# A two-layer tower: the first layer's experts on rows sorted by expert, and the work between the attentions as one step list

## What was changed

The first layer's experts now run on sorted rows: each batch of 1,024 tokens gets 3,072 slots (16 tiles of hits and 8 for the padding of each expert to whole tiles), worked off as 12 pairs of 128-row tiles. ScalarE scales each token's row by each of its two gates, GpSimd scatters these rows to DRAM by an indirect DMA per tile and choice, pairs are read back, and two indirect gathers per tile bring the results back to the tokens. All work between the attentions is one list of steps that every engine walks in the same order, with PSUM banks handed out from a ring of eight; batch 0's projection and routing are woven into the first attention's last unit. The clearing of the second layer's sorted rows, which stood behind the first attention, is cut in six parts inside the second attention.

```diff
+TOP0 = 2
+SLOTS0 = (S * TOP0 // P + E0) * P
+NQ0 = SLOTS0 // (2 * P)
+def shared_steps(c):
+    return [("sup", c, m) for m in range(len(HCH))] + [("sdn", c, half) for half in range(2)]
+def pair_steps(b, q):
+    out = [("pt", b, q + 2)] if q + 2 < NQ0 else []
+    if 0 <= q + 1 < NQ0:
+        out += [("pu", b, q + 1, 0), ("pu", b, q + 1, 1)]
+    return out + ([("pd", b, q)] if q >= 0 else [])
+def latent_steps(c):
+    out = [("ytr", c, k) for k in range(KD)] + [("lat", c, 0), ("lat", c, 1)]
+    for i in range(4):
+        out += [("pc", 4 * c + i), ("pm", 4 * c + i)]
+    return out + [("vv", c, 0), ("vv", c, 1)]
+def middle():
+    steps = project_steps(1)
+    cut = steps.index(("xsd", 1)) + 1
+    out = [("left",)] + steps[:cut] + shared_steps(0) + steps[cut:] + [("xrow", 0)]
+    out += [("xpick", 1, i) for i in range(4)] + shared_steps(1) + route_steps(1)[4:] + [("xrow", 1)]
+    for q in range(-2, NQ0):
+        out += pair_steps(0, q)
+    out += shared_steps(2)
+    for q in range(-2, NQ0):
+        out += pair_steps(1, q)
+        if q >= 3 and q - 3 < 8:
+            out.append(("comb", 0, q - 3))
+    out += norm_steps(0) + shared_steps(3) + latent_steps(0)
+    tail = latent_steps(1)
+    for t in range(8):
+        out += [("comb", 1, t)] + tail[2 * t:2 * t + 2]
+    return out + norm_steps(1) + latent_steps(2) + latent_steps(3)
...
+        seq0 = PLANS[0].sequence()
+        seq0 = weave(seq0, seq0.index(("scores", NU - 1, 0, 0)), 1, project_steps(0) + route_steps(0))
+        STEPS = [Steps(PLANS[0], [(RING, seq0), (WIDE, middle())]),
...
 # GpSimd
+            def scatter0(b):
+                pool.wait_ge(pos_in[0], b + 1)
+                pool.wait_ge(xrow_in, NROW * (b + 1))
+                for t in range(8):
+                    for k in range(TOP0):
+                        nc.gpsimd.indirect_dma_start(
+                            xs0_d[b], bass.IndirectOffsetOnAxis(posu[:, 8 * b + t, k:k + 1].bitcast(U32), 0),
+                            xrow[:, TOP0 * t + k, :], None).then_inc(sc0_out[b], 16)
...
+            scatter0(0)
+            scatter0(1)
+            bank, n = STEPS[0].bank_uses(("xot", 1, 1, KD - 1))
+            pool.wait_ge(mx_free[0][bank], n)
+            for t in range(12):
+                gather0(t)
             pool.wait_ge(w_l1, 16 * 11)
-            add_bias(8, bp_sb)
-            for s in range(NPC0, NPC0 + 16):
-                third_part(s, QW)
+            for q in range(4):
+                third_part(NPC0 + q, QW)
+            gather0(12)
+            gather0(13)
+            third_part(NPC0 + 4, QW)
+            gather0(14)
+            third_part(NPC0 + 5, QW)
+            gather0(15)
+            third_part(NPC0 + 6, QW)
+            third_part(NPC0 + 7, QW)
+            batch_bias(0)
+            for q in range(8, 16):
+                third_part(NPC0 + q, QW)
+                if q == 11:
+                    batch_bias(1)
...
 # TensorE
+                def pair_up0(b, q, part, at):
...
+                    for i in range(2):
+                        e = pe.value_load(eidi[0:1, b, 2 * q + i:2 * q + i + 1], min_val=0, max_val=E0 - 1)
+                        for m in ((0, 1), (2,))[part]:
+                            c0, n = HCH[m]
+                            for k in range(KD):
+                                mm = pe.matmul(ps[0:n, bank, (m % 2) * 256 + i * P:(m % 2) * 256 + (i + 1) * P],
+                                               up_sb[:, k, ds(e, 1), c0:c0 + n].rearrange("p e f -> p (e f)"),
+                                               xgT0[:, q % 2, i, k, :], start=(k == 0), stop=(k == KD - 1))
+                    mm.then_inc(mx_mm[0], 1)
+                def pair_down0(b, q, at):
+                    qq = NQ0 * b + q
+                    pe.wait_ge(hq_in, 2 * qq + 2)
+                    bank = ring_bank(at)
+                    for i in range(2):
+                        e = pe.value_load(eidi[0:1, b, 2 * q + i:2 * q + i + 1], min_val=0, max_val=E0 - 1)
+                        for m, (_, n) in enumerate(HCH):
+                            mm = pe.matmul(ps[:, bank, i * D:(i + 1) * D], hq0[0:n, qq % 2, m, i * P:(i + 1) * P],
+                                           dn_sb[0:n, m, ds(e, 1), :].rearrange("p e d -> p (e d)"),
+                                           start=(m == 0), stop=(m == 2))
+                    mm.then_inc(mx_mm[0], 1)
...
 # SyncE: the second layer's sorted rows
-            for g, n in enumerate(SLOTS):
-                for i in range(4):
-                    r = n // 4
-                    sp.dma_start(xs_d[g][i * r:(i + 1) * r, :].rearrange("(p r) (a d) -> p (r a) d", p=P, d=P),
-                                 zero.unsqueeze(1).broadcast_to([P, 2 * r // P, P])).then_inc(xs_clear, 16)
...
+                    if layer == 1:
+                        clear_rows(v - 2)
```

More of the change, by code:

```diff
@@ L323, in lm_tower @@
         xs_d = [nc.dram_tensor(f"sorted_x{g}", [n, D], F32, kind="Internal").ap() for g, n in enumerate(SLOTS)]
+        xs0_d = [nc.dram_tensor(f"sorted0_x{b}", [SLOTS0, D], BF16, kind="Internal").ap() for b in range(B)]
+        ys0_d = [nc.dram_tensor(f"sorted0_y{b}", [SLOTS0, D], BF16, kind="Internal").ap() for b in range(B)]
         ys_d = [nc.dram_tensor(f"sorted_y{g}", [n, D], F32, kind="Internal").ap() for g, n in enumerate(SLOTS)]
@@ L441, in first_loads, with clear_rows @@
                 pieces_stored(n)
-                sp.wait_ge(dve_left, 1 if layer == 0 else 5)
+                if layer == 0:
+                    sp.wait_ge(dve_left, 1)
+                else:
+                    sp.wait_ge(mx_mm[0], STEPS[0].where[("sdn", NQ - 1, 1)][0] + 1)
                 load(layer, 0, 0)
                 load(layer, 1, 1)
+            def clear_rows(i):
+                for g, part in ((0, i), (1, i)):
+                    r = SLOTS[g] // 6 // P * P
+                    end = SLOTS[g] if part == 5 else (part + 1) * r
+                    sp.dma_start(xs_d[g][part * r:end, :].rearrange("(p r) (a d) -> p (r a) d", p=P, d=P),
+                                 zero.unsqueeze(1).broadcast_to([P, 2 * (end - part * r) // P, P])).then_inc(xs_clear, 16)
             def attention_dma(layer):
@@ L475, in _ @@
             sp.dma_start(wq_sb[:], kparts(w_proj)).then_inc(w_proj_in, 16)
+            sp.wait_ge(late, 1)
+            for b in range(B):
+                sp.dma_start(xs0_d[b].rearrange("(p r) d -> p r d", p=P),
+                             zero.bitcast(BF16).unsqueeze(1).broadcast_to([P, SLOTS0 // P, D])).then_inc(clear0, 16)
             sp.wait_ge(dve_left, 3)
@@ new lines, in gather0 @@
+            def gather0(t):
+                b = t // 8
+                if t % 8 == 0:
+                    for a in range(NY):
+                        pool.wait_ge(y0_out[a], 16 * len(range(a, NQ0 * (b + 1), NY)))
+                if t >= 4:
+                    pool.wait_ge(comb0, t - 3)
+                for k in range(TOP0):
+                    nc.gpsimd.indirect_dma_start(
+                        yg0[:, t % 4, k, :], None, ys0_d[b],
+                        bass.IndirectOffsetOnAxis(posu[:, t, k:k + 1].bitcast(U32), 0))\
+                      .then_inc(yg0_in[t % 4], 16)
@@ new lines, in batch_bias @@
+            def batch_bias(b):
+                pool.wait_ge(x_norm[1], 4 * b + 4)
+                for c in (2 * b, 2 * b + 1):
+                    hc = h[:, c * TQ:(c + 1) * TQ, :]
+                    nc.gpsimd.tensor_tensor(hc, hc, bp_sb[:].unsqueeze(1).broadcast_to([P, TQ, D]), ALU.add)\
+                      .then_inc(biased, 1)
+            pool.wait_ge(clear0, 16 * B)
+            scatter0(0)
+            scatter0(1)
+            bank, n = STEPS[0].bank_uses(("xot", 1, 1, KD - 1))
+            pool.wait_ge(mx_free[0][bank], n)
@@ L815, in normalize_of @@
                                                       rstd8[:, t:t + 1], ALU.subtract, ALU.mult)
-                    ins.then_inc(x_norm, 1)
+                    ins.then_inc(x_norm[i], 1)
+                E, K = (E0, E1)[layer], (TOP0, TOP1)[layer]
+                r_ge, r_sc, r_oh, r_hit = ((ger0, scr0, oh0, hit0), (ger, scr, oh, hitb))[layer]
+                r_over, r_scan, r_base, r_slot = ((over0, scan0, base0, slot0), (over, scan, base, slotted))[layer]
+                r_ix, r_ixf = ((ix0, ixf0), (ri8, rxf))[layer]
+                done = 16 + E
                 def pick_of(b, part):
-                    t0 = 8 * b
-                    full = [P, 8, TOP1, E1]
+                    by = bis0 if layer == 0 else scr
+                    top = mx0 if layer == 0 else rx8[:, 8 * b:8 * b + 8, :]
+                    full = [P, 8, K, E]
                     if part == 0:
@@ L843, in scan_ranks @@
                 def scan_ranks(b, k, bank):
-                    last = scan[:, 1, :]
+                    hops = (1, 2, 4) if layer == 0 else (1, 2, 4, 8, 16)
+                    last = r_scan[:, 1, :]
                     dve.wait_ge(late, 5)
```

(210 more changed lines are left out.)

601 lines of the change are left out of this document (200 added, 401 removed).

## The program it belongs to

```python
# x: (2, 1024) token ids, D = 256
h = embedding(x) + lora(x)
h = h + sparse_attention(layernorm(h))         # 16 heads, 307 keys of 1024
h = h + moe0(layernorm(h))                     # the part that changes
h = h + latent_attention(layernorm(h))         # 16 heads, causal, latents of 64
h = h + moe1(layernorm(h))                     # 32 experts of 128, top 4

def moe0(xf):                                  # 8 experts, hidden 352, top 2
    scores = sigmoid(xf @ gate_w.T)
    _, sel = top_k(scores + expert_bias, 2)
    # every token goes to its two experts as bf16 rows, scaled by its score ahead of the product
    routed_in = xf[token_ids] * scores_sorted[:, None]
    hid = square(relu(routed_in @ w_up[e].T))  # bf16
    routed = hid @ w_down[e].T                 # rounded to bf16
    shared = square(relu(xf @ shared_w_up.T)) @ shared_w_down.T   # f32
    return routed summed over the two experts + shared
```

## Baseline

| what | value |
|---|---|
| median of 3 runs | 1092.53 us |
| the profiled execution's own time | 1089.85 us |
| its span | 1088.1 us |
| TensorE matmul busy | 908.5 us (83%) |
| TensorE weight loads | 531.9 us (49%) |
| VectorE busy | 669.7 us (62%) |
| ScalarE busy | 525.6 us (48%) |
| GpSimd busy | 301.3 us (28%) |
| moved by DMA | 118.08 MB, mean 109 GB/s |

### One profiled run, no edit

How to read it: one execution, slowest core, us unless ns; L and a number is a source line. 1 busy time by engine, 2 the same in 40 slices (tenths; PEclk the granted TensorE clock), 3 DMA queues, 4 the chain that set the end, 5 groups by cost and what they waited for, 6 DMA issues and landing times. The chain is left out here.

```text
span 1088.1 us, 16758 instructions
## 1 busy us (share of the span) xinstructions
PE 908.5 (83%) x5542; PEld 531.9 (49%) x5542; DVE 669.7 (62%) x1706; ACT 525.6 (48%) x793; POOL 301.3 (28%) x376
## 2 busy tenths in 40 slices
PE   4757899999999898887779999999987569998800
PEld 2424433333576565563333444444443558997700
DVE  2495577775356667665379888888834553345623
ACT  1222156677526455455222666666664236665500
POOL 7673300000100100004221222122212776045165
PEclk9889779999979999999766999999988879999955
DMA  4014325240599200002934233344000979889653
GB/s 139 22 58 80 89 45 70 40 76 11 111 293 287 62 1 1 1 0 80 152 118 59 41 45 47 46 60 59 2 1 20 392 245 314 243 279 289 204 157 104
DMA packets 111726, 118.08 MB, mean 109 GB/s; under 512 B 12049, under 2 KB 96193, under 8 KB 110625
## 3 DMA queue, kind: packets, MB, share of 16 engines
q1 hardware_dynamic: 104048, 95.20, 35.6%
q0 software_dynamic: 7600, 21.90, 6.9%
HBM read 65.40 MB, written 54.42 MB: 110 GB/s over the span
## 5 line engine op out<-in xcount | busy, mean ns | idle before, releaser
L1169 ACT ACTIVATE arena<-ps 128x1024 f32<-128x1024 f32 (+5 forms) x288 | 240.6, 881 | 173.3 <-PE ps L1446 171.9
L1485 PE MATMUL ps<-ks,arena 96*128 96x307 bf16 (+4 forms) x640 | 188.2, 343 | 7.0 <-issue 1.8
L1446 PE MATMUL ps<-arena,ks 97*128 97x512 bf16 (+5 forms) x576 | 153.7, 352 | 0.3
L761 DVE TENSOR_REDUCE mA<-ps 128x1 f32<-128x512 f32 (+3 forms) x216 | 135.0, 665 | 22.2 <-PE ps L1490 13.5
L1463 PE MATMUL ps<-arena 128*32 128x512 f32 (+5 forms) x1152 | 136.0, 544 | 2.4 <-ACT arena L1169 1.2
L1485 PEld LDWEIGHTS ps<-ks,arena 96*128 96x128 bf16 x640 | 57.8, 99 | 136.7 <-issue 44.4
L761 DVE TENSOR_REDUCE mbf<-ps 128x1 bf16<-128x307 f32 x256 | 103.7, 472 | 20.4 <-PE ps L1485 19.6
L1099 DVE COPY tail<-wbig 128x512 f32 x128 | 56.4, 440 | 81.7 <-issue 49.9
L692 POOL DMA_INDIRECT oN<-sorted_y,wk_sb x64 | 62.9, 982 | 95.5 <-DMA sorted_y<-tail 66.7
L1401 PE MATMUL ps<-tail 128*128 128x128 f32 x512 | 69.7, 279 | 8.4 <-ACT tail L1337 5.3
L1446 PEld LDWEIGHTS ps<-arena,ks 97*128 97x128 bf16 (+2 forms) x576 | 58.3, 111 | 34.2 <-ACT arena L1169 10.9
(11 more groups left out here) (195 smaller groups left out, 1455.4 us busy)
## 6 DMA issues: line engine op xcount, KB each, us to landing
sorted_x<-wk_sb SPq DMA_DIRECT2D x8, 2048.0 KB, 17.5
ks<-sorted_x SPq DMA_DIRECT2D x64, 256.0 KB, 3.9
sorted_y<-tail SPq DMA_DIRECT2D x64, 256.0 KB, 3.2
arena<-q_parts SPq DMA_DIRECT2D x96, 128.0 KB, 4.5
wbig<-in_e_w SPq DMA_DIRECT2D x8, 1024.0 KB, 16.4
q_parts<-arena SPq DMA_DIRECT2D x16, 384.0 KB, 2.5
ks<-k_parts SPq DMA_DIRECT2D x48, 128.0 KB, 7.5
k_parts<-arena SPq DMA_DIRECT2D x8, 384.0 KB, 2.5
```

The costliest lines, as they stand in the source:

```text
L761: nc.vector.tensor_reduce(o, ps[:, bank, 0:per * w].rearrange("p (j k) -> p j k", j=per), AX.X, ALU.max).then_inc(free[bank], 1)
L1169: nc.scalar.activation(pT[0:n, g % 2, 2 * pair:2 * pair + 2, 0:w], ps[0:n, 2 * pair:2 * pair + 2, 0:w], ACT.Exp).then_inc(p_in[layer], 1)
L1446: mm = pe.matmul(ps[0:n, 2 * pair + j, 0:w], ks[0:QROWS + 1, a, hd, c * chunk:c * chunk + n], qs[0:QROWS + 1, a, hd, qh * QW + q0:qh * QW ...
L1485: mm = pe.matmul(ps[:, bank, j * w:(j + 1) * w], qs[0:QROWS, a, hd + j, qt * P:(qt + 1) * P], ks[0:QROWS, a, hd + j, k0:k0 + w], start=(j ...
```

## Timing with the edit

Slower: a run takes 16.5% more time than it did.

The kernel with the change takes 1271.18 us (median of 4 runs, 1266.78 to 1281.05) where the kernel before takes 1091.9 us: a ratio of 1.165, with a 95% interval of 1.162 to 1.169. It is 179 us slower.

What follows compares the result with a forecast made beforehand. The prediction took TensorE to carry most of the 271 us between the attentions. It summed -65 + 5 + 15 + 20 - 20 = -45 us, from 1092.5 to 1048 us, range 1008 to 1083 us.

Steps and rivals of the forecast that it cites:

- 65 us of dense expert work go, 5 us come back for the short moves: First layer's experts on TensorE: 0.375 of the rows saves 65 us; the up product's shorter moves give 5 us back.
- Register reads: 56 us at most, 20 us counted: Expert numbers read into registers six times per pair: 144 reads at 0.39 us, 56 us at most, 20 us counted.
- 15 us of waiting for the first pair's rows: Before the first pair: TensorE stands about 15 us because the first batch's scatter waits for scaled rows.
- One list gains 20 us in the projection, norm and latents: Between the attentions: about 100 us of projection, norm and latents become one list, waits filled by other steps, 20 us gained.
- the 104 us assumed: Old first-layer experts: estimated TensorE time, 82.2 us in a 120 us window scaled to the 152 us they run.
- The stated way to slower: Between the attentions: all register reads exposed (56 us), second batch's gathers hold latents back another 40 us; about 1108 us.

Runs made afterwards that it cites:

- both edits: The kernel with the change, with loads issued one pair ahead and each tile's expert a program constant instead of a register read: 1105.42 us, 1.016 of before.

## Looking back

### Why the prediction was wrong

The main cause: a pair of 128-row tiles was taken for TensorE work of 1.6 us with under 1 us of register reads, and took 10.0 us, because it runs as a closed circle. SyncE issues the load of a later pair only behind the store of an earlier one, the store waits for the copy of the pair just done, and TensorE's list has the later pair's turn ahead of anything else it could do. In one pair of 10.89 us in the middle of batch 0 lie a load of 2.6 us from issue to first use, 7.2 us from the turn to the copy (six register reads and the products at half clock), and 1.1 us for the copy and the issue of store and load. Issuing each store one place later, so that the loads come one pair earlier, and fixing the experts in the program instead of reading them, and nothing else, brought the kernel from 1271.2 to 1105.4 us: 166 of the 179 us lost.

Point by point:

- "65 us of dense expert work go, 5 us come back for the short moves" was right in kind. With loads one pair ahead and constant experts the 24 pairs take 74 us, against roughly 116 us for the old experts (157.3 us from their first turn to their last down product, less an estimated 41 us of the shared expert's chunks that stood among them). But the rows that the new form saves are only worth this if TensorE does not wait between the pairs.
- The step that failed first was never said: that reading a pair's rows back costs nothing, for the sum had no term for it. The order of loads and stores on SyncE, both in the full diff, was not followed against the order of turn, up and down on TensorE. Issuing each store one place later took 76 us off, and the turns' wait for rows fell from 79.8 to 12.5 us, all of the rest before the first pair.
- "Register reads: 56 us at most, 20 us counted" failed too. The bound was taken from a copy's issue time on VectorE, 0.39 us. On TensorE constant experts in place of the 144 reads took 96 us off: 3.95 us of each pair at the same granted clock of 0.50, 0.66 us a read. With the loads one pair ahead, reading each expert once instead of three times took 60 us off for 96 reads, a part of it through a clock that rose from 0.50 to 0.67. The work queued around the reads did not cover them.
- The clock had no term. With TensorE 43% busy (400 to 500 us) the granted clock stood at 0.50 in the pairs, where the old experts had 0.98 at 90% busy (328 to 485 us); with loads one pair ahead and constant experts it was 0.90. The Trainium skill, page "TensorE: Matmul & The Clock Gate", section "What's actually happening", says that the low clock is the default state and activity lifts it; this trace agrees. The low clock made the circle longer but was not the first cause: with constant experts alone a pair in the middle of batch 0 fell from 10.89 to 6.58 us with the clock at 0.50 both times, and it rose once both edits had taken idle time away. What it cost is seen there: against constant experts alone TensorE's busy time for the pairs fell by 26 us (81.1 to 55.2).
- "15 us of waiting for the first pair's rows" was right: 14.1 us after. With loads one pair ahead and constant experts, scaling batch 0's rows 35 us earlier on ScalarE took 14 us off.
- "One list gains 20 us in the projection, norm and latents" was wrong in sign. Outside the pairs the new form has 88 us more: 98.4 for 43.2 us from 285.0 us to the first turn of expert rows, 96.4 for 70.8 us from the last down product to the last value product, and 538.6 for 531.8 us behind it. Some 34 us of it are chunks of the shared expert that moved there and 14 us the wait just named; about 40 us are left. Between the last down product and the last value product TensorE stands 20.3 us for batch 1's normalized rows: GpSimd issues the last gathers that they need at 686.2 us, between its value pieces, and the normalized rows are written from 700.1 us. And the attention's last unit, with batch 0's projection and routing woven in, ends only at 313.7 instead of 285.0 us, 29 us for work that by estimate took TensorE about 18 us before (half of the stage from 285.0 to 320.8 us). How those 40 us divide among the orders of the list was not tried.

The miss of 223 us is thus 175 us in the pairs (239 for 64) and about 60 us in the list (40 for -20), less 12 us because the old experts took more than the 104 us assumed. The stated way to slower, all reads exposed (56 us) and the latents held back 40 us by the gathers, named right suspects. Of the second 20.3 us came true, but the reads measured 96 us, and neither term holds the load of a pair's rows. It gave 1108 us; put into the prediction's own sum, 56 for 20 and 40 on top, the two come to 1124 us.

The load's latency was readable before: the page of the old kernel gave 3.9 us from issue to landing for the second layer's reads of sorted rows. The Trainium skill, page "DMA: Bandwidth & Descriptors", section "Anatomy of one DMA", gives about 2.0 us as the fixed part of a DMA issued from GpSimd, whatever its size; the load here, of 128 KB and issued from SyncE, took 2.4 us by the median. The page speaks of the other path; this trace is in line with it.

The reads of sorted rows, of the second layer before and of the first layer after (count, KB each, median us to landing):

```profile
ks<-sorted_x SPq DMA_DIRECT2D x64, 256.0 KB, 3.9
```

```profile
oN<-sorted_x SPq DMA_DIRECT2D x24, 128.0 KB, 2.4
```

### What to carry to other kernels

A transfer runs ahead only if nothing on its queue in front of it waits for the work that it should run ahead of: write down, for one turn of the loop, each queue's order and look for a circle before counting busy time. Value reads into a register of the engine that bounds the loop are serial time there; read once, early, for all uses. Work that is cut to three eighths is worth nothing when every turn of the loop waits for the turn before; here the idle time also came with the low clock (0.50 granted), at which the products that were left took longer.

### What the runs showed of the hardware

- A register read on TensorE's queue cost 0.66 us: with six reads a pair took 7.16 us from turn to copy, with none 3.21 us, both at a granted clock of 0.50. Only 2.6 us of the 3.95 us show as issue time ahead of the products; the rest is overlap of the products, which stood in six groups from 447.76 to 454.02 us with the reads (6.3 us) and ran together in 2.8 us without. Constant experts fix the products' addresses too, so this is a read together with its use.
- TensorE 43% busy in even portions (400 to 500 us) stayed at the granted clock of 0.50 throughout, and 64% busy with the loads one pair ahead (400 to 450 us) did too. With loads ahead and constant experts 65% busy (384 to 471 us) had 0.90. At nearly the same busy share the last two stood at different levels; why was not tried.
- Clearing 16 MB of DRAM inside the second attention cost little: all behind the last value product took 531.8 us before and 538.6 us after, with a wait of 7.1 us before the attention's first product that VectorE ended, as large as the difference. The clearing alone was not tried.
